# Two of six chain links, and the statistics beside them, placed within the projection

### What does this kernel compute?

```python
# layer 0: linear attention (4 heads of 32), applied to the normalized image
qkv = einsum('bchw,oc->bohw', gn(x), w_qkv)
k = softmax(k, axis=-1)                      # over the pixels
context = einsum('bhdn,bhen->bhde', k, v)
out = einsum('bhde,bhdn->bhen', context, q)
x = x + einsum('bchw,oc->bohw', out, w_out) + b_out
# layer 1: 3 x 3 convolution, 128 to 128 channels, pad 1
x = x + conv(gn(x), weight)
```

### What does the change do?

Four links stay ahead of the projection, with three units and no statistics between them. Links five and six follow the first and second projection. `take_x1` of the first two projections comes after link six. Fifteen projections have a unit each, four of them two statistics, and the moments, variance and key scaling of the next image come one or two projections later. The first projection waits for `a_full`.

```diff
+MATRICES = 4
...
-        for n in range(CHAIN):
+        for n in range(MATRICES):
             out += [("chain", n), ("fold", n + 1)]
-            work(1)
-            statistics(1)
+            work(1 if n < MATRICES - 1 else 0)
         for g in range(BLOCKS):
-            out += [("project", g), ("take_x1", g), ("load", BLOCKS + g + RING)]
-            work(1 if g % 4 < 3 else 0)
-            statistics(1 if g < HALVES - BLOCKS - CHAIN else 0)
+            out += [("project", g)]
+            if g < CHAIN - MATRICES:
+
+                out += [("chain", MATRICES + g), ("fold", MATRICES + g + 1)]
+            taken = range(CHAIN - MATRICES) if g == CHAIN - MATRICES - 1 else (g,) if g >= CHAIN - MATRICES else ()
+            out += [("take_x1", n) for n in taken]
+            out.append(("load", BLOCKS + g + RING))
+            work(1 if g < BLOCKS - 1 else 0)
+            statistics(2 if g in (2, 4, 6, 8) else 1 if g < 12 else 0)
             if following:
-                out += {10: [("moments",)], 11: [("mean",), ("deviation",)], 12: [("variance",), ("eps",)],
-                        14: [("scale_key",)]}.get(g, [])
+                out += {12: [("moments",)], 13: [("mean",), ("deviation",)], 14: [("variance",), ("eps",)],
+                        15: [("scale_key",)]}.get(g, [])
...
             def project(q, g):
                 r = BLOCKS + g
+                if g == 0:
+
+                    pe.wait_ge(chain_in, CHAIN * q + MATRICES + 1)
```

### What does the profiler show before the change?

How to read it: one execution, slowest core, us unless ns; L and a number is a source line. 1 busy time by engine, 2 the same in 40 slices (tenths; PEclk the granted TensorE clock), 3 DMA queues, 4 the chain that set the end, 5 groups by cost and what they waited for, 6 DMA issues and landing times.

```text
span 1945.6 us, 25770 instructions
## 1 busy us (share of the span) xinstructions
PE 1787.4 (92%) x8712; PEld 1321.6 (68%) x8712; DVE 1474.7 (76%) x2027; ACT 1028.7 (53%) x1551; POOL 166.1 (9%) x89
## 2 busy tenths in 40 slices
PE   2998999989989899898998899998999989999787
PEld 1763777657776688657776588755877667875565
DVE  6445787967788687877788678796787957786998
ACT  1648554665537555375554655456554755547332
POOL 1001000010000000001000100001000010000110
PEclk9989999999999999999999999998999989999888
DMA  6456333643437342472344533364343633225112
GB/s 259 141 153 237 109 120 109 218 162 98 137 112 259 103 136 93 142 257 86 128 130 166 202 109 119 109 217 163 109 130 116 225 104 98 76 89 164 57 49 87
DMA packets 65070, 271.22 MB, mean 139 GB/s; under 512 B 7344, under 2 KB 8624, under 8 KB 55728
## 3 DMA queue, kind: packets, MB, share of 16 engines
q1 hardware_dynamic: 63360, 268.46, 41.8%
q10 hardware_dynamic: 1584, 1.05, 0.2%
HBM read 202.38 MB, written 67.11 MB: 139 GB/s over the span
## 4 chain that ended last, share of the span: by engine, by line
PE 75%; issue 12%; DVE 10%; ACT 1%; DMA 1%; DVEq 0%; SPq 0%; POOL 0%; ACTq 0%; POOLq 0%
PE conv_ps L370 12%; PE conv_ps L371 11%; PE conv_ps L372 11%; PE gram_ps L439 10%; PE wide_ps L407 10%; PE wide_ps L465 10%; PE wide_ps L426 5%; PE wide_ps L419 5%; DVE win_lo L736 1%; DMA x_img<-in_x 1%; DVE points L731 1%; DVE x_stats L637 1%; DVE stage L778 1%; DVE std L817 1%; DVE weighted L721 1%
## 5 line engine op out<-in xcount | busy, mean ns | idle before, releaser
L370 PE MATMUL conv_ps<-win_hi,wc_hi 128*128 128x512 f32 x1152 | 519.6, 451 | 24.9 <-DVE far_sum L748 17.1
L371 PE MATMUL conv_ps<-win_lo,wc_hi 128*128 128x512 f32 x1152 | 463.4, 402 | 0.0
L372 PE MATMUL conv_ps<-win_hi,wc_lo 128*128 128x512 f32 x1152 | 462.1, 401 | 0.0
L533 ACT ACTIVATE xt<-wide_ps 128x512 f32<-128x512 f32 x256 | 153.0, 598 | 453.7 <-PE wide_ps L419 453.7
L561 ACT ACTIVATE win_hi<-points,rstd 128x1024 fp32r<-128x1024 f32 x192 | 219.1, 1149 | 204.9 <-DVE points L716 83.6
L370 PEld LDWEIGHTS conv_ps<-win_hi,wc_hi 128*128 128x128 f32 x1152 | 220.4, 191 | 88.6 <-issue 41.5
L736 DVE SCALAR_TENSOR_TENSOR win_lo<-points,rstd,win_hi 128x1024 fp32r<-128x1024 f32 x192 | 243.9, 1277 | 25.7 <-ACT win_hi L561 25.7
L371 PEld LDWEIGHTS conv_ps<-win_lo,wc_hi 128*128 128x128 f32 x1152 | 221.2, 192 | 58.5 <-issue 20.1
L875 POOL TENSOR_TENSOR diffs<-x_img 128x1024 f32<-128x1024 f32 x64 | 151.9, 2373 | 1251.0 <-DVE points L731 1251.0
L372 PEld LDWEIGHTS conv_ps<-win_hi,wc_lo 128*128 128x128 f32 x1152 | 219.7, 191 | 55.9
L407 PE MATMUL wide_ps<-x_ring,wk_now 128*128 128x512 f32 x512 | 256.1, 625 | 1.6 <-DVE wk_now L661 1.3
(11 more groups left out here) (102 smaller groups left out, 1796.6 us busy)
## 6 DMA issues: line engine op xcount, KB each, us to landing
x_ring<-in_x SPq DMA_DIRECT2D x256, 512.0 KB, 3.8
out<-stage SPq DMA_DIRECT2D x64, 1024.0 KB, 4.8
x_pair<-in_x SPq DMA_DIRECT2D x112, 512.0 KB, 3.8
x_img<-in_x SPq DMA_DIRECT2D x8, 1024.0 KB, 12.9
stage<-in_w_top ACTq DMA_DIRECT2D x1, 192.0 KB, 21.8
stage<-in_w_middle ACTq DMA_DIRECT2D x1, 192.0 KB, 23.1
stage<-in_w_bottom ACTq DMA_DIRECT2D x1, 192.0 KB, 24.3
ident<-in_identity ACTq DMA_DIRECT2D x1, 64.0 KB, 5.3
```

Source lines behind the costliest of these rows:

```text
L370: pe.matmul(ps_out, w_hi, m_hi, start=start, stop=False)
L371: pe.matmul(ps_out, w_hi, m_lo, start=False, stop=False)
L372: return pe.matmul(ps_out, w_lo, m_hi, start=False, stop=stop)
```

### What were the times without the change?

| what | before |
|---|---|
| median of 3 runs | 1946.85 us (1946.82 to 1948.82) |
| the profiled execution | 1947.82 us, its span 1945.6 us |
| TensorE matmul, busy | 1787.4 us (92%) |
| VectorE, busy | 1474.7 us (76%) |
| ScalarE, busy | 1028.7 us (53%) |
| mean granted TensorE clock | 0.97 |
| convolution matmul, mean | 451, 402 and 401 ns on its three lines |
| statistics of a half block (L637), mean | 683 ns |
| `x1_img` taken (L550), mean | 1116 ns |

### Faster or slower?

Change in run time: +1.7%.

The changed kernel takes 1982.05 us (median of 4 runs, 1978.79 to 1985.18) against 1947.6 us for the kernel before, measured beside it: a ratio of 1.0173, 95% interval 1.0161 to 1.0186. It is 1.7% slower. The profiled executions have spans of 1976.7 and 1945.6 us, 31.1 us apart.

A forecast was written before the change was run, and what follows sets the result against it. TensorE was taken to bound the kernel, with VectorE setting the length only of the six small matrices' stretch. Terms +2, +2.8 and +1, summed as about +5 us, gave 1952 us, range 1944.5 to 1957.5.

The forecast's parts named there:

- +2: Six middle images: net +0.35 us each, 2 us slower in all.
- +2.8: Last attended image: no statistics to win from, a unit moves away before a_full, TensorE stands; about +2.8 us.
- +1: First image: two projections of 5.86 us now stand ahead of the offset ScalarE waits for; about +1 us.
- the two longest waits there shrink from 1.95 and 1.72 to about 1.3 and 1.1 us: Between the small matrices: statistics of 0.68 us each leave, so second and third link come about 0.6 and 1.2 us earlier.
- the last two links cost nothing: Last two links: their waits of about 0.6 us each move behind projections and cost nothing.
- TensorE then waits about 2.2 us for `a_full`: After link four: no unit there, VectorE first does two far sums and the weighted tile; TensorE stands about 2.2 us.
- 0.65 us ahead of the third projection: Third projection: x1's offset comes only after the second, and a bank ScalarE reads twice is needed; some 0.65 us wait.
- the way to no loss that was named: Ahead of the first projection: VectorE, freed of statistics, reaches a_full 1 us sooner than counted; over six images, 1946 us.
- Net +0.35 us for each middle image: Six middle images: 2.5 us less idle time against added waits of about 2.2 and 0.65 us.
- The projections, with one unit more each, still leave VectorE behind TensorE's time: Projections: VectorE busy 42.43 of 53.40 us before, roughly 6 us of units and statistics more, still behind TensorE.
- The shorter chain waits take 2.5 us of idle time out of each image: Stretch of the small matrices: two shorter waits and two links moved behind projections, together 2.5 us less idle time.

### Why the prediction missed: the right gaps, without what stood behind them

The prediction was slower by 5 us, to 1952 us (its terms, +2, +2.8 and +1, add up to 5.8); the kernel became slower by 34 us in the medians (1947.6 to 1982.05). There are two causes, and a run for each.

The main cause is the unit of convolution (nine matmuls) that no longer stands between the fourth small matrix and the first projection. TensorE waits 2.18 us there for the matrix `a_full`, and then runs the next matmuls at half clock: the first projection takes 3.39 us for what takes 1.88 later in the same image, and the granted clock in that projection reads 0.50. With the unit put back in that place alone, and one taken out later, the kernel took 1952.46 instead of 1982.05 us, its span 26.5 of 31.1 us shorter, with the projection at 1.98 us and the clock at 1.00.

The second cause is at the end of the image. The variance of the next image now comes two projections later, so VectorE scales the key weights 0.8 us ahead of the next key product, where it did so 3.6 us ahead. VectorE then stood idle for 2.3 to 2.9 us (the stand) ahead of the first vector instruction of the loop's body, in each of the five rounds that branch back, 12.4 us in all. With the statistics and variance steps put back in early places alone the stand was gone and the kernel took 1967.64 us; with the late variance alone, in the kernel before, the stand was there and the kernel took 1962.54 instead of 1948.4 us.

The two weigh more than the 31.1 us of the spans, because the change also wins: with both undone the span was 1934.2 us, 11.4 less than before. The empty place cost 26.5 us with the late steps in the kernel and 31.6 without them; the late steps cost 10.9 us with the empty place in the kernel and 16.0 without it.

Against the prediction's terms the 31.1 us divide otherwise, since it had counted the wait of 2.2 us and set it against the shorter waits. From link two to the next key product the six middle images lost 9.8 us (predicted 2). Between that product and the product of the square sum, where the stand shows, they lost 12.7 (in no term). The first image lost 5.6 (predicted 1), the stretch from link two of the last image to the end 5.4 (predicted 2.8), and 2.4 came back in the blocks. So the largest piece that the sum missed is the stand.

Point by point:

- *With the statistics gone from between the small matrices, the two longest waits there shrink from 1.95 and 1.72 to about 1.3 and 1.1 us, and the last two links cost nothing.* Right: 1.35 and 1.12 us, and the waits of 0.57 and 0.62 us ahead of links five and six in image 3 are gone. The two are the waits of links three and four, not of the second and third; link two waited 0.51 us in both kernels.
- *TensorE then waits about 2.2 us for `a_full`, and 0.65 us ahead of the third projection.* Right in place; 2.18 us, and 0.41 where 0.65 was said. VectorE did not reach `a_full` 1 us sooner, the way to no loss that was named.
- *Net +0.35 us for each middle image.* This step failed. The gap was priced as idle time only. The half clock behind it is 1.43 us in image 3 of the changed kernel (5.58 us from the first to the second projection, against 4.15 with the unit back). Up to the next key product this image lost 1.6 us. By the Trainium skill (TensorE: Matmul & The Clock Gate, Part 1), the array's clock is set from how busy TensorE has been recently, and is either 1.2 or 2.4 GHz. By that rule a gap can be paid again in the work behind it; the trace agrees, 3.39 us against 1.88.
- *The projections, with one unit more each, still leave VectorE behind TensorE's time.* True as a share, 42.93 of 51.80 us from the third projection on, but it stood in for a term that is missing: the later moments, variance and key scaling were in the sum at nothing, and they cost about 2.45 us in each of five rounds. This step failed too. The sum had read VectorE's slack, 42.43 busy of 53.40 us, and not the one place where its time of arrival counts.
- *The last attended image loses 2.8 us.* Right in place, mis-sized: link two to the square sum took 5.3 us more (71.6 to 76.8 us). The half clock had been left out here too; its first projection took 3.78 us, and the second began 6.91 us after it.
- *The first image loses about 1 us.* Mis-sized: its square sum came 5.9 us later after link two. The late variance alone, in the kernel before, gave 4.0 of it: VectorE prepares the convolution's first tile only behind the key scaling, and the square sum behind that.
- *The shorter chain waits take 2.5 us of idle time out of each image.* This fits what is left once both causes of loss are taken away: with the unit put back and the statistics and variance steps early, the kernel took 1936.28 us, 0.65% less than before, and an image 229.1 to 230.1 us where it had taken 231.5 to 232.1. What lost was the empty place ahead of the projection and the late variance, not the two links beside the projections.

What is behind the stand. It came only with the taken branch (five of five rounds that branch back, not the one that leaves the loop, with the same code) and only with the late variance and key scaling, which were moved together; which of their waits matters was not separated. Neither the wait that the change added on TensorE (stand 12.7 us without it) nor the place of the scaling in the code makes it (scaling moved alone by one projection: 1948.67 us, no stand). In image 3 the first instruction behind the branch began 5.7 us after the scaling with the stand (887.03 to 892.74), 5.8 us with the late variance alone, and 6.05 us in the kernel before, where ScalarE's last square came first. So if some 5.7 us have to pass, they were just covered before; the change moved the scaling 2.8 us towards the end, and 2.45 us came out. The later place of the branch alone would not give that: VectorE's last instruction of the image ended 1.7 us after the key product had begun in the kernel before and 2.6 us in the changed one, 0.9 us later. That the 5.7 us are a fetch of code is argued, not shown. The Trainium skill (Runtime: NRT & Kernel Launch, Instruction fetch mechanics) states that a taken branch to a page that isn't loaded must wait for its transfer. By that rule there can be a wait at every branch back and none where the loop is left; the rounds of the changed kernel agree. Why it seems to count from the scaling and not from the branch stays open.

The two repairs together gave 5.1 us more than their sum, and most of that is the clock. In the kernel with the statistics and variance steps put back alone, the half clock behind the same 2.18 us lasted longer in some images (6.95 us from the first to the second projection in image 3, 5.79 in image 4). Over images 1 to 7 these stretches add up to 45.0 us there and to 40.7 in the changed kernel, which is 4.3 of the 5.1. Why the half clock lasts longer behind the same wait stays open.

### What carries over to other kernels?

Where work is moved out from between dependent steps, look at what the last dependent step now faces: if the engine that sets the pace has nothing of its own left there, the gap costs its length and can cost the half clock behind it (here 2.18 us and 1.4 to 2.8 more). The half clock cost nothing where another engine set the pace (71.13 us with it and without, in images 1 and 3 of the kernel before). Leave one independent piece of work ahead of the first user of a result.

An engine with a fifth of its time free can still be late at one place. Follow what the first instruction after a loop's branch waits for, on each engine, and be wary of moving a late wait towards the branch: here 2.8 us nearer cost 2.45 us a round. "issue" in the idle bracket of the first instruction of the body is the sign.

### What did the runs show that was not expected?

- A wait of 2.18 us, behind waits of 1.35 and 1.12 us, was followed by half clock in every middle image of the changed kernel. In the kernel before, the waits of 1.95 and 1.72 us with a unit between each left the clock at 1.00 in images 2 to 6; in image 1 the clock fell behind the 1.95 us, to 0.55 between 346.50 and 350.50, and in the kernel before with the late variance alone it fell in images 2 and 5 (0.61 and 0.79 behind the same wait). No time was lost by it: in the kernel before all six middle images took 71.1 us from link two to the next key product.
- The same wait of 2.18 us cost 1.4, 1.6 and 2.8 us of slower work in different images (5.58, 5.79 and 6.95 us from the first to the second projection, less 4.15).
- VectorE began the loop's body no sooner than about 5.7 us after the key scaling when the loop branched back, and 3.3 us after it when the loop was left (in the changed kernel 887.03 to 892.74, and 1593.6 to 1596.88). It does not hold for any wait: in the kernel before VectorE waited for the last unit's product until 870.36 and began the body at 874.32, 3.96 us later, released by ScalarE.
